# Second attention: the table of bias and mask added by VectorE as it takes the maxima, two heads' products at once, and other forms in the projection

## The chip, the cores and the metric

One Trainium2 chip, 8 cores, one program on each. Two cores share an element of the batch: both compute its attentions in full, and each writes half of its tokens at the end. The cores exchange nothing. The metric is the time of the slowest core in device microseconds, the median of several runs.

## The reference

```python
x = x + attn_a(layernorm(x))     # 16 heads of 8
x = x + ffn(layernorm(x))
x = x + attn_b(layernorm(x))     # the second attention, 16 heads of 64
x = x + ffn(layernorm(x))        # x: (4, 1024, 128) fp32
...
# attn_b
q = l2norm(xn @ Wq) * q_scale; k = l2norm(x @ Wk) * k_scale    # two null keys ahead of k
sim = q @ k.T * 8
sim = sim + slopes * -abs(jcol - irow)       # a bias by distance, a slope for each head
sim = where(jcol > irow, -max, sim)          # causal
out = softmax(sim) @ v                       # two null values ahead of v
return out.reshape(b, n, h * dh) @ Wout
```

## The kernel before

The stages follow each other: first attention, feed-forward, second attention, feed-forward. The second attention runs in two halves of 8 heads (`HALF`). Each half is a `project_b` and an `attend_b`; every engine has one instruction queue that it works through in order, and a block of one half begins on an engine as soon as that engine is through with the one before. Semaphores stand between engines, and the order inside a queue is written out by hand.

`project_b` goes over 8 tiles of 128 tokens. TensorE projects queries, keys and values into `psM0`, `psM1` and `psO`. ScalarE squares, VectorE sums the squares, ScalarE takes the root, VectorE clamps it at 1e-12 (L1517), inverts it (L1519) and scales queries and keys (L1527). Each operand is then split into a high and a low fp16 part: VectorE casts the keys (L1533), ScalarE the queries, GpSimd scales the queries (L1484) and subtracts (L1472, L1477). TensorE turns both parts; ScalarE, and for the last two tiles of keys VectorE (L1501), copies them to `qa` and `ka`. The sync queue (SP) moves parts between partitions: the high part of the queries to `qb`, the low part of the keys to `kb`, the high part of the keys to `kc` and over its own low part in `ka`. Rows of `qb`, `kb` and `kc` from 64 on hold the bias, split into fp16 parts.

`attend_b` needs the maximum of each query's scores ahead of the exponentials. `max_scores_b` has TensorE compute rough scores of one tile of 128 queries, from high parts and bias rows (91 rows, L1269), adds the mask of the diagonal block with an identity and `upper` (L1271), and puts them in `psM0` or `psM1` in turns; `take_max_b` has VectorE reduce them (L1299). One filling of a buffer is a use: k = 0 to 3 for query tiles 7 to 4, k = 4 for tiles 3 and 2, k = 5 for tiles 1 and 0 and the null keys. Then GpSimd splits the maxima into three fp16 parts (`maximum`), TensorE turns them (k = 6, L1258), VectorE copies them to `turned` (L1292), and SP stores them in rows 91 to 93 of `qb` (`store_max`, L1690). The scores of head n wait for that store (`m_loaded`). The uses for later heads are woven into the units of a head by a fixed table:

```python
EARLY = {6: [0], 7: [1], 8: [2]}           # for head n + 2
LATE = {0: [3], 1: [4], 2: [5], 6: [6]}    # for head n + 1
```

A head has 9 units of four 128x128 blocks of scores, keys by queries: two products each and the mask (L1608, L1609, L1612). ScalarE takes each exponential twice, in fp16 and fp32 (L1714), and GpSimd (units 0, 1, 5, 7) or VectorE (the others, L1791) subtracts for the low part. Three units later TensorE multiplies by the values (L1643 to L1645). VectorE divides by the sums (`divide_b`, L1317, L1319). `hi`, `lo` and `full` are rings of six units.

## Time and profile before

| | |
|---|---|
| median of 3 runs | 649.47 us (648.95 to 650.32) |
| profiled execution | 648.14 us |
| its span, slowest core (core 3) | 646.3 us; the cores 642.1 to 646.3 |
| busy in the span | PE 532.0 us (82%), DVE 481.9 (75%), ACT 418.4 (65%), POOL 303.7 (47%) |
| projection, first half | about 288 to 341 us |
| eight heads, first half | 347.4 to 442.6 us |

PE is TensorE, PEld its loading of weights, DVE VectorE, ACT ScalarE, POOL GpSimd, SP the queue that issues transfers. Times in a row count from the start of the span. A line number is one of the kernel before.

### The profile page before, as it was taken

How to read it: one execution, taken by the hardware profiler on the slowest of the kernel's cores; microseconds unless marked ns; L12 is line 12 of the kernel's file. 1: busy time of each engine (PE TensorE's matmuls, PEld its weight loads, DVE VectorE, ACT ScalarE, POOL GpSimd, SP SyncE). 2: the span in 40 equal slices, each digit the busy share in tenths (PEclk: the TensorE clock that was granted, in tenths of full speed). 3: DMA queues.
4: the chain of work that ended last, by engine and by line, in shares of the span. 5: the costliest groups of instructions: out<-in, count | busy, mean ns of one | idle time of the engine just before them, and what ended most of it. 6: DMA issues, size and time to landing. Idle time of an engine off the chain costs nothing. (4 is left out here: it accounts for less than half of the span.)

```text
span 646.3 us, 15783 instructions; the slowest of 8 cores (642.1 to 646.3 us)
## 1 busy us (share of the span) xinstructions
PE 532.0 (82%) x6254; PEld 325.3 (50%) x6254; DVE 481.9 (75%) x883; ACT 418.4 (65%) x793; POOL 303.7 (47%) x413
## 2 busy tenths in 40 slices
PE   3258998889889976968767899998768899999965
PEld 2112233233223334543335788885336788888844
DVE  5597898999896016759996788877996588886474
ACT  2503788888788924536853787788783578878641
POOL 4110455455546521605743656664671356656163
PEclk9655899999999979789955999999996999999997
DMA  4584101000000038004451000002245000000610
GB/s 112 160 141 128 62 6 36 3 3 2 2 8 2 2 117 274 2 8 78 85 108 38 2 3 4 3 4 59 49 74 107 2 3 4 3 4 2 194 68 17
DMA packets 28281, 32.01 MB, mean 50 GB/s; under 512 B 6317, under 2 KB 23863, under 8 KB 27455
## 3 DMA queue, kind: packets, MB, share of 16 engines
q1 hardware_dynamic: 28209, 31.01, 19.5%
q8 instruction: 51, 0.84, 0.5%
q14 instruction: 21, 0.17, 0.1%
HBM read 21.63 MB, written 1.84 MB: 36 GB/s over the span
## 5 line engine op out<-in xcount | busy, mean ns | idle before, releaser
L912 ACT ACTIVATE aa_prob<-aa_psS 128x512 f32<-128x512 f32 x256 | 139.6, 596 | 55.9 <-PE aa_psS L1027 53.9
L930 DVE TENSOR_REDUCE aa_mx<-aa_psM 128x2 f32<-128x1024 f32 x128 | 148.4, 1219 | 16.3 <-PE aa_psM L1034 15.4
L1714 ACT ACTIVATE tb_hi<-b_psS 128x512 f16<-128x512 f32 x144 | 87.8, 610 | 46.5 <-PE b_psS L1609 42.1
L1299 DVE TENSOR_REDUCE tb_nm<-b_psM 128x1 f32<-128x512 f32 (+7 forms) x128 | 91.9, 751 | 21.0 <-PE b_psM L1271 14.7
L1770 POOL TENSOR_TENSOR tb_lo<-tb_full,tb_hi 128x512 f16<-128x512 f32 x64 | 73.9, 1156 | 68.8 <-ACT tb_full L1714 68.2
L1034 PE MATMUL aa_psM<-aa_k,aa_q 48*128 48x512 bf16 x256 | 77.3, 432 | 23.7 <-DVE aa_mx L930 12.2
L870 POOL TENSOR_TENSOR aa_prob<-aa_prob,aa_near 128x256 f32<-128x256 f32 x64 | 46.7, 730 | 93.2 <-ACT aa_prob L912 93.0
L1608 PE MATMUL b_psS<-tb_qa,tb_ka 128*128 128x128 f16 x576 | 89.0, 222 | 0.5 <-ACT tb_full L1714 0.3
L1609 PE MATMUL b_psS<-tb_qb,tb_kb 94*128 94x128 f16 x576 | 88.8, 222 | 0.0
L1714 ACT ACTIVATE tb_full<-b_psS 128x512 f32<-128x512 f32 x144 | 88.0, 611 | 0.0
L1027 PE MATMUL aa_psS<-aa_q,aa_k 51*128 51x512 bf16 x256 | 81.5, 397 | 4.2 <-DMA aa_q<-aa_mT 4.2
L1643 PE MATMUL b_psO<-tb_v,tb_hi 128*128 128x65 f16 x576 | 66.5, 194 | 0.9 <-POOL tb_lo L1770 0.9
L1645 PE MATMUL b_psO<-tb_v,tb_lo 128*128 128x65 f16 x576 | 66.7, 193 | 0.0
L1644 PE MATMUL b_psO<-tb_v,tb_hi 128*128 128x64 f16 x576 | 66.4, 192 | 0.0
L1791 DVE TENSOR_TENSOR tb_lo<-tb_full,tb_hi 128x512 f16<-128x512 f32 x80 | 55.4, 705 | 13.2 <-ACT tb_full L1714 13.0
L1269 PE MATMUL b_psM<-tb_kc,tb_qb 91*128 91x512 f16 x192 | 54.9, 361 | 5.0 <-DVE tb_nm L1299 2.7
L1609 PEld LDWEIGHTS b_psS<-tb_qb,tb_kb 94*128 94x128 f16 x576 | 56.9, 99 | 0.0
L1608 PEld LDWEIGHTS b_psS<-tb_qa,tb_ka 128*128 128x128 f16 x576 | 55.6, 99 | 2.2 <-ACT tb_full L1714 0.6
L1643 PEld LDWEIGHTS b_psO<-tb_v,tb_hi 128*128 128x128 f16 x576 | 54.0, 98 | 4.6 <-ACT tb_full L1714 1.0
L1644 PEld LDWEIGHTS b_psO<-tb_v,tb_hi 128*128 128x128 f16 x576 | 53.0, 98 | 0.8 <-issue 0.3
L1645 PEld LDWEIGHTS b_psO<-tb_v,tb_lo 128*128 128x128 f16 x576 | 53.0, 97 | 0.0
L1091 PE MATMUL aa_psO<-aa_prob,aa_vst 128*32 128x256 f32 (+1 forms) x576 | 42.2, 376 | 1.3 <-ACT aa_oT L901 1.3
(255 smaller groups left out, 1097.5 us busy)
## 6 DMA issues: line engine op xcount, KB each, us to landing
tw<-in_tw_dram SPq DMA_DIRECT2D x2, 2048.0 KB, 13.7
perm<-in_perm_dram SPq DMA_DIRECT2D x1, 2048.0 KB, 11.2
tb_kb<-tb_ka SPq DMA_DIRECT2D x8, 256.0 KB, 4.9
tb_ka<-tb_ka SPq DMA_DIRECT2D x8, 256.0 KB, 3.9
tb_qa<-in_tw_dram SPq DMA_DIRECT2D x1, 2048.0 KB, 9.4
tb_ka<-in_tw_dram SPq DMA_DIRECT2D x1, 2048.0 KB, 16.6
parts<-pa_parts SPq DMA_DIRECT2D x6, 256.0 KB, 2.5
tb_qb<-tb_qa SPq DMA_DIRECT2D x6, 256.0 KB, 3.5
```

The source lines that it names most:

```text
L912: nc.scalar.activation(prob[:, kb % 4, h, half * 512:half * 512 + 512], psS[(at * 4 + 2 * half + h) % 3][:], ACT.Exp).then_inc(exp_done, 1)
L930: v.tensor_reduce(mx[:, tile % 2, :, tile // 2], psM[which][:].rearrange("p (h q) -> p h q", h=2), AX.X, ALU.max, negate=True).then_inc(us ...
L1027: mm.matmul(psS[at % 3][:], head(k, rows[h], i * 2 + h, kb * P, (kb + 1) * P), head(q, rows[h], i * 2 + h, half * 512, half * 512 + 512), ...
L1034: return mm.matmul(psM[which][:, h * 512:h * 512 + 512], head(q, qk_rows[h], p * 2 + h, qb * P, (qb + 1) * P), head(k, qk_rows[h], p * 2 + ...
L1299: ins = v.tensor_reduce(nm[:, q:q + 1], M[:, col:col + (q + 1) * P], AX.X, ALU.max, negate=True)
L1608: m.matmul(out, row("ka", P, n, *keys), row("qa", P, n, *queries), start=True, stop=False)
L1609: ins = m.matmul(out, row("kb", B_ROWS, n, *keys), row("qb", B_ROWS, n, *queries), start=False, stop=(q != kb))
L1643: m.matmul(out, hi[:, r, cols], v1, start=False, stop=False, skip_group_check=True)
L1644: m.matmul(out[:, 0:DB], hi[:, r, cols], v2, start=False, stop=False, skip_group_check=True)
L1645: ins = m.matmul(out, lo[:, r, cols], v1, start=False, stop=(q == kb), skip_group_check=True)
L1714: a.activation(to[:, r, :], psS[(par + u) % 2][:], ACT.Exp).then_inc(s["exp_done"], 1)
L1770: p.tensor_tensor(lo[:, r, :], full[:, r, :], hi[:, r, :], ALU.subtract).then_inc(s["lo_pool"], 1)
```

## The change

The bias and the mask leave TensorE's products for the maxima. A new input `b_dist`, made on the host with the other constants, holds for each head the bias by key in fp32 and -1e30 above the diagonal; the 512 KB of a head are loaded into one of three buffers (`dist`), three heads in the projection and the rest by `load_dist` from the queue of `store_max`. VectorE adds the table to the product in PSUM and takes the minimum of the negated sum in one instruction. The product now has 64 rows, the high parts alone; heads with odd numbers have them in partitions 64 to 127, so that from head 2 on a use serves two heads, one in `psM0` and one in `psM1`, with products of the lower and the upper rows of the array in turns. `kc`, `upper` and the copies and moves of rows that fed the maxima are gone. The uses have a new place in the heads. GpSimd and VectorE share the low parts anew (five of nine units on GpSimd), ScalarE writes two of the pieces that GpSimd copied. In the projection the clamp and the cast become a fused scaling, which for the high part of the keys reads PSUM again; every second copy of turned keys goes from ScalarE to VectorE; the moves between partitions go by heads of even and odd number.

```diff
+PROJECTED = [((0,), k) for k in range(3)]
+AT_ONCE = [((0,), k) for k in range(3, TURN + 1)] + [((1,), k) for k in range(3)]
+
+
+def uses_in(n, u):
+
+    found = [((1,), 3 + u)] if n == 0 and u < 3 else []
+    if u == (7 if n == 1 else 6) and n + 1 < HALF:
+        found.append(((n + 1,), TURN))
+    at = {4: 0, 6: 1, 8: 2, 10: 3, 12: 4, 13: 5} if n < 2 else {0: 0, 2: 1, 4: 2, 7: 3, 9: 4, 11: 5}
+    a, k = n // 2 * 2 + 2, at.get(n % 2 * UNITS + u)
+    if k is not None and a < HALF:
+        found.append(((a, a + 1), k))
+    return found
...
+def number_uses():
+
+    number, buffer, free, last = {}, {}, {}, [0, 0]
+    for heads, k in PROJECTED + AT_ONCE + [e for n in range(HALF) for u in range(UNITS) for e in uses_in(n, u)]:
+        for h in heads:
+            r = len(number)
+            b = h % 2 if len(heads) == 2 else r % 2
+            number[h, k], buffer[h, k], free[h, k] = r, b, last[b]
+            last[b] = r + 1
+    return number, buffer, free
+
+
+NUMBER, BUFFER, FREE = number_uses()
...
-LO_POOL = (0, 1, 5, 7)
+LO_POOL = ((0, 2, 4, 5, 7), (0, 2, 4, 6, 8))
+LO_DVE = [[u for u in range(UNITS) if u not in p] for p in LO_POOL]
+
+PARTS_BEFORE = (4, 6, 2, 4)
+NULL_BEHIND = (4, 6, 2, 4)
...
+        "dist": sb("dist", [P, 3, L], F32),
+        "nm": sb("nm", [P, 4, NT], F32), "rest": sb("rest", [P, NT], F32), "nmax": sb("nmax", [P, 2, NT], F32),
+        "null": sb("null", [P, 4, NT, NNULL], F32), "nullx": sb("nullx", [P, NT, NNULL], F32),
...
+def rows_of(h):
+
+    return slice(h % 2 * DB, h % 2 * DB + DB)
+
+def max_scores_b(nc, t, pe, hf, heads, k):
+
+    m, s = nc.tensor, t["sems_b"][hf]
+
+    if heads == (0,) and k == 0:
+
         pe.wait_ge(s["q_normed"], NT)
...
+    if heads == (0,) and k == 1:
+        pe.wait_ge(s["k_hi"], NT)
+    free = max(FREE[h, k] for h in heads)
+    if free:
+
+        pe.wait_ge(s["use_done"], free)
+    M = {h: t[f"psM{BUFFER[h, k]}"] for h in heads}
+    if k == TURN:
+
+        h = heads[0]
+        pe.wait_ge(s["null_parts"], h + 1)
+        m.transpose(M[h][:, 0:P // 2].bitcast(F16), t["turn"][:], t["identh"][:]).then_inc(s["use_ready"], 1)
         return
...
+    ends = {}
+    for q, col in (FIRST_TILES if heads[0] == 0 else MAX_TILES)[k]:
+
+        if heads == (0,):
+            pe.wait_ge(s["qa_done"], q + 1)
+            pe.wait_ge(s["ka_done"], q + 1)
         end = (q + 1) * P
         for a in range(0, end, 512):
             z = min(end, a + 512)
...
-        ins = m.matmul(M[:, col + q * P:col + end], t["identb"][:], t["upper"][:], start=False, stop=True)
...
-        ins = v.tensor_reduce(nm[:, q:q + 1], M[:, col:col + (q + 1) * P], AX.X, ALU.max, negate=True)
...
+            for h in heads:
+                ends[h] = m.matmul(M[h][:, col + a:col + z], t["qa"][rows_of(h), h, q * P:q * P + P],
+                                   t["ka"][rows_of(h), h, a:z], start=True, stop=True)
+    if k == TURN - 1:
+        if heads == (0,):
+
+            pe.wait_ge(s["rows"], 16 if hf else 32)
+            pe.wait_ge(s["q_hi_moved"], 16 * NT)
+        for h in heads:
+            for q in range(NT):
+                out = M[h][:, NULL_COL + q * NNULL:NULL_COL + (q + 1) * NNULL]
+                m.matmul(out, t["qa"][0:P, h, q * P:q * P + P], t["null_a"][:, hf * HALF + h, :], start=True, stop=False)
+                ends[h] = m.matmul(out, t["qb"][0:B_M, h, q * P:q * P + P],
+                                   t["null_b"][:, hf * HALF + h, :], start=False, stop=True)
+    for h in heads:
+        ends[h].then_inc(s["use_ready"], 1)
+
+def take_max_b(nc, t, dve, hf, heads, k):
+
+    v, s = nc.vector, t["sems_b"][hf]
+    dve.wait_ge(s["use_ready"], NUMBER[heads[-1], k] + 1)
+    for h in heads:
+        M = t[f"psM{BUFFER[h, k]}"]
+        nm, null, nmax = t["nm"][:, h % 4], t["null"][:, h % 4], t["nmax"][:, h % 2]
+        if k == TURN:
+
+            if h > 0:
+                dve.wait_ge(s["m_loaded"], h * 16)
+                dve.wait_ge(s["pv_done"], (h - 1) * UNITS + 3)
+            v.tensor_copy(t["turned"][:], M[:, 0:P // 2].bitcast(F16)).then_inc(s["use_done"], 1)
+            return
+        if k == 0:
+
+            dve.wait_ge(s[f"dist{h % 3}"], 16 * (h // 3) + 16)
+            if h >= 4:
+                dve.wait_ge(s["null_parts"], h - 3)
+        for q, col in (FIRST_TILES if heads[0] == 0 else MAX_TILES)[k]:
+            w = (q + 1) * P
+            ins = v.tensor_tensor_reduce(M[:, col:col + w], M[:, col:col + w], t["dist"][:, h % 3, L - w:L], -1.0, 3e38,
+                                         ALU.add, ALU.min, nm[:, q:q + 1])
+        if k < TURN - 1:
+            ins.then_inc(s["use_done"], 1)
+            continue
+        ns = M[:, NULL_COL:NULL_COL + NT * NNULL].rearrange("p (t n) -> p t n", n=NNULL)
+        v.tensor_reduce(nmax, ns, AX.X, ALU.max, negate=True).then_inc(s["nm_chain"], 1)
+        v.tensor_copy(null, ns).then_inc(s["use_done"], 1)
+    if k == TURN - 1:
+
+        dve.wait_ge(s["nm_chain"], heads[-1] + 1)
+        dve.wait_ge(s["use_done"], NUMBER[heads[-1], k] + 1)
+        for h in heads:
+            nm = t["nm"][:, h % 4]
+            v.tensor_tensor(nm, nm, t["nmax"][:, h % 2], ALU.min).then_inc(s["nm_ready"], 1)
 
...
-        sp.dma_start(t["kc"][DB:B_M, :, :], rows[0:B_M - DB]).then_inc(s["rows"], 16)
+        sp.dma_start(t["kb"][DB:B_ROWS, :, :], d["b_krows"][hf]).then_inc(s["rows"], 16)
+        if last:
+
+            sp.wait_ge(last["use_done"], len(NUMBER))
+        for h in range(3):
+            sp.dma_start(t["dist"][:, h], d["b_dist"][hf * HALF + h]).then_inc(s[f"dist{h}"], 16)
...
+            sp.wait_ge(s["k_lo_moved"], 32 * i + 32)
+            for par in range(2):
+                sp.dma_start(heads_of("ka", rows_of(1 - par), par, cols), heads_of("ka", rows_of(par), par, cols))\
+                  .then_inc(s["k_hi_doubled"], 16)
...
-            if i < NT // 2 - 1:
-                sp.wait_ge(s["qa_done"], 2 * i + 2)
-                sp.dma_start(t["qb"][0:DB, :, cols], t["qa"][0:DB, :, cols]).then_inc(s[f"rows{i}"], 16)
+            sp.wait_ge(s["qa_done"], 2 * i + 2)
+            for par in range(2):
+                sp.dma_start(heads_of("qb", rows_of(0), par, cols), heads_of("qa", rows_of(par), par, cols))\
+                  .then_inc(s["q_hi_moved"], 16)
             if i > 0:
                 double(i - 1)
             sp.wait_ge(s["ka_done"], 2 * i + 2)
-            if i < NT // 2 - 1:
-                sp.dma_start(t["kc"][0:DB, :, cols], t["ka"][0:DB, :, cols]).then_inc(s[f"rows{i}"], 16)
-            sp.dma_start(t["kb"][0:DB, :, cols], t["ka"][DB:P, :, cols]).then_inc(s["k_lo_moved"], 16)
+            for par in range(2):
+                sp.dma_start(heads_of("kb", rows_of(0), par, cols), heads_of("ka", rows_of(1 - par), par, cols))\
+                  .then_inc(s["k_lo_moved"], 16)
...
-            if 3 <= i <= NT:
+            if 3 <= i <= NT and i % 2:
...
+        def scaled_rows(to, i, j, name):
+
+            v.scalar_tensor_tensor(out=to, in0=rn[:, i % 2, j].unsqueeze(2).broadcast_to([P, HALF, DB]), scalar=1e12,
+                                   in1=ps[j][i % 2][:], op0=ALU.min, op1=ALU.mult).then_inc(s[name], 1)
...
+            if i >= 4 and i % 2 == 0:
+                take_turned(i - 3)
             dve.wait_ge(s["rooted"], i + 1)
-            v.tensor_scalar(root[:, i % 2], root[:, i % 2], 1e-12, None, ALU.max).then_inc(s["rn"], 1)
-            dve.wait_ge(s["rn"], i * 2 + 1)
             v.reciprocal(rn[:, i % 2], root[:, i % 2]).then_inc(s["rn"], 1)
-            dve.wait_ge(s["rn"], i * 2 + 2)
+            dve.wait_ge(s["rn"], i + 1)
             for j, (to, name) in enumerate(((qn, "q_normed"), (kn, "k_normed"))):
                 if j == 0 and i >= 2:
 
                     dve.wait_ge(s["q_scaled"], i - 1)
                 if j == 1 and i >= 2:
                     dve.wait_ge(s["k_lo"], i - 1)
-                v.tensor_tensor(to[:, i % 2], ps[j][i % 2][:],
-                                rn[:, i % 2, j].unsqueeze(2).broadcast_to([P, HALF, DB]), ALU.mult)\
-                 .then_inc(s[name], 1)
+                scaled_rows(to[:, i % 2], i, j, name)
             dve.wait_ge(s["k_normed"], i + 1)
             if i >= 2:
                 dve.wait_ge(s["ka_turned"], i - 1)
-            v.tensor_copy(kp[:, i % 2, :, 0, :], kn[:, i % 2]).then_inc(s["k_hi"], 1)
+            scaled_rows(k_high[:, i % 2, :, 0, :], i, 1, "k_hi")
...
+        def load_dist(h):
+
+            sp.wait_ge(s["use_done"], NUMBER[h - 3, TURN - 1] + 1)
+            sp.dma_start(t["dist"][:, h % 3], d["b_dist"][hf * HALF + h]).then_inc(s[f"dist{h % 3}"], 16)
+
         for n in range(HALF):
             store_max(n)
+            for h in {0: (3, 4), 1: (5, 6), 3: (7,)}.get(n, ()):
+                load_dist(h)
...
+            w = NT * NNULL
+            for to in (turn[:, T_P1:T_P1 + w], turn[:, T_P1B:T_P1B + w]):
+                a.activation(to, nullx[:].rearrange("p t n -> p (t n)"), ACT.Exp)
...
-            run(p.tensor_copy(turn[:, T_P1:T_P1 + w], nullp[:]))
-            run(p.tensor_copy(turn[:, T_P1B:T_P1B + w], turn[:, T_P1:T_P1 + w]))
...
+    dist = np.broadcast_to((slopes[:, None] * (key - (NT - 1) * P))[:, None, :], (HB, P, L)).astype(np.float32)
+    dist[:, :, (NT - 1) * P:][:, np.arange(P)[None, :] > np.arange(P)[:, None]] = -1e30
```

## Rows read from the trace of the kernel before

**Rows 1.** Busy us by engine (instructions), granted clock, DMA share and GB/s, two stretches.
```profile
405.65:417.72 12.07, 11.34 (x227) 10.22 (x227) 10.28 (x22) 9.55 (x21) 7.42 (x13) 1.00 0.02 4
429.80:439.48 9.68, 8.99 (x200) 8.67 (x200) 5.41 (x10) 9.02 (x20) 4.95 (x6) 1.00 0.01 3
```
**Rows 2.** Timeline: start, length, engine; first store, first scores, last exponential of the half.
```profile
344.63 0.79 SPq L1690 DMA_DIRECT2D tb_qb<-tb_turned  x1
347.36 0.31 PE L1608 MATMUL b_psS<-tb_qa,tb_ka 128*128 128x128 f16 x1
...
441.88 0.68 ACT L1714 ACTIVATE tb_full<-b_psS 128x512 f32<-128x512 f32 x1
```
**Rows 3.** Timeline of VectorE and GpSimd in the projection, the first row from its start.
```profile
293.15 0.18 DVE L1517 TENSOR_SCALAR tb_root<-tb_root 128x16 f32<-128x16 f32 x1 [0.28 <-ACT tb_root L1456]
...
307.30 1.15 POOL L1477 TENSOR_TENSOR tb_hi<-tb_full,tb_hi 128x512 f16<-128x512 f32 x1
307.82 0.67 DVE L1517 TENSOR_SCALAR tb_root<-tb_root 128x16 f32<-128x16 f32 x1
308.52 0.25 DVE L1519 RECIPROCAL tb_rn<-tb_root 128x16 f32<-128x16 f32 x1
308.80 1.29 DVE L1527 TENSOR_TENSOR tb_full<-b_psM,tb_rn 128x512 f32<-128x512 f32 x2
...
310.13 1.00 DVE L1533 CAST tb_lo<-tb_full 128x512 f16<-128x512 f32 x1
311.05 1.27 DVE L1511 TENSOR_REDUCE tb_ss<-tb_sq 128x8 f32<-128x512 f32 x2
...
312.83 0.67 DVE L1517 TENSOR_SCALAR tb_root<-tb_root 128x16 f32<-128x16 f32 x1
```
**Rows 4.** Timeline of VectorE in the projection's tail.
```profile
330.22 1.00 DVE L1533 CAST tb_lo<-tb_full 128x512 f16<-128x512 f32 x1
331.14 0.68 DVE L1501 COPY tb_ka<-b_psS 128x1024 f16<-128x1024 f16 x1
...
341.70 0.17 DVE L1308 TENSOR_TENSOR tb_nm<-tb_nm,tb_nmax 128x8 f32<-128x8 f32 x1
```
**Rows 5.** Timeline of VectorE in a middle head.
```profile
407.09 1.23 DVE L1299 TENSOR_REDUCE tb_nm<-b_psM 128x1 f32<-128x1024 f32 x1 [0.34 <-PE b_psM L1271]
408.23 0.68 DVE L1791 TENSOR_TENSOR tb_lo<-tb_full,tb_hi 128x512 f16<-128x512 f32 x1
408.83 1.95 DVE L1299 TENSOR_REDUCE tb_nm<-b_psM 128x1 f32<-128x896 f32 x2
...
414.34 0.17 DVE L1304 TENSOR_REDUCE tb_nmax<-b_psM 128x8 f32<-128x16 f32 x1
...
414.77 0.18 DVE L1317 RECIPROCAL tb_rsum<-b_psO 128x4 f32<-128x4 f32 x1
```
**Rows 6.** Timeline of TensorE in a middle head; in brackets its idle time and the releaser.
```profile
406.28 0.22 PE L1258 MATMUL b_psM<-wb_identh,tb_turn 128*128 128x128 f16 x1 [0.73 <-POOL tb_turn L1761]
```
**Rows 7.** Timeline of TensorE in the first attention; 51*128 and 128*32 are rows*columns used.
```profile
151.44 0.39 PE L1027 MATMUL aa_psS<-aa_q,aa_k 51*128 51x512 bf16 x1
151.45 0.60 PE L1034 MATMUL aa_psM<-aa_k,aa_q 48*128 48x512 bf16 x2
151.67 0.38 PE L1027 MATMUL aa_psS<-aa_q,aa_k 51*128 51x512 bf16 x1
151.98 0.64 PE L1091 MATMUL aa_psO<-aa_prob,wb_big 128*32 128x256 f32 x8
152.55 0.39 PE L1027 MATMUL aa_psS<-aa_q,aa_k 51*128 51x512 bf16 x1
```
**Rows 8.** One line's instructions on VectorE: count, ns least/median/most.
```profile
L441 DVE SCALAR_TENSOR_TENSOR f_mw<-tb_qa,f_g,f_mw x14: 337/358/542, 624.1 to 628.3; 128x128 f32<-128x128 f32 x14
L441 DVE SCALAR_TENSOR_TENSOR f_mw<-tb_ka,f_g,f_mw x14: 405/535/875, 629.9 to 636.3; 128x192 f32<-128x192 f32 x14
```
**Rows 9.** Transfers by tensor: size and median us from issue to landing.
```profile
wb_big<-in_wq_dram SPq DMA_DIRECT2D x1, 512.0 KB, 17.3
```

181 lines of the change are left out of this document (55 added, 126 removed).

## The prediction

> **What bounds the kernel now.** Read first the busy time of each engine over one head of the second attention, and over the last one [rows 1]. In a middle head TensorE is busy 11.34 of 12.07 us and VectorE 10.28, ScalarE 9.55, GpSimd 7.42. In the stretch that has no maxima to find for a later head, TensorE needs 8.99 of 9.68 and VectorE 5.41. So the middle heads are TensorE's, VectorE is close behind, and the maxima cost 2.4 us a head in time. Then the timeline, for the length of the stage: the first half's scores start at 347.36 and the last exponential starts at 441.88 and lasts some 0.6, so eight heads take 95.1 us [rows 2]. The second half runs the same code. In the projection VectorE's timeline repeats itself after 312.83 - 307.82 = 5.01 us with hardly a gap, so there VectorE is the bound [rows 3].
>
> **Projection, per tile of 128 tokens.** Gone is the clamp of the roots, 0.70 from its start to the next, though it handles 16 elements: the same clamp took 0.18 where GpSimd stood still, and here it ends at 308.49, with GpSimd's subtraction (307.30 and 1.15 long) [rows 3]. Gone is the cast, 0.92 from start to start [rows 3]. In its place the high part of the key is scaled again from PSUM; the nearest row is the scaling of one operand, (310.13 - 308.80)/2, less the wait at the end, about 0.60 [rows 3]. Moved to VectorE is every second copy of turned keys, 0.6 each, 0.30 a tile, by its neighbours of 1024 elements [rows 4]. Sum: 5.01 - 0.70 - 0.92 + 0.60 + 0.30 = 4.29, a gain of 0.72. If the new reciprocal, which now begins as early as the clamp did, waited for GpSimd in its place, half of that would go. I take 0.60 for seven and a half intervals in each half: 9 us in all. Bounds: 0 (another engine's chain keeps the 5.01) and 11. Two edits are taken as free under that VectorE time: the copies of `kc` are gone, the moves between partitions are twice as many and half as large on the sync queue, which has 10 us for each group of six.
>
> **Tail of the projection, and head 0.** From the last cast to the last step of head 0's maxima VectorE needs 341.87 - 330.22 = 11.7 us [rows 4]. Four copies of rows, each half a turned copy's partitions and at most its 0.68, and the waits for the rows go, one more turned copy comes in. Less the two small GpSimd copies ahead of the transpose, I count 2 us in the first half and 1 in the second, where the output product of the first half stands between: 3 us. Bounds: 0 (the moves of the last keys, two after each other, become the last to land) and 5.
>
> **Maxima on VectorE.** The price of one reduction, start to start: 1024 elements 1.14 (408.23 - 407.09), 896 and 768 together 1.95 long with the pipe's end [rows 5]; that is about 1.04 ns for an element and 0.07 us for the instruction, or 5.35 us for the 4608 elements of a head, and 0.43 for the small steps after the last (414.77 - 414.34). The fused add and minimum is in no row. Low bound: the same 5.35. High bound: as if it were two passes, an addition and a reduction, 10.7. I take the low one and 0.1 us for each instruction, since a second input from SBUF costs the neighbouring two-input operations nothing (the low parts go from 408.23 to 408.83, 0.60 for 512) [rows 5]. For scalar_tensor_tensor the fastest of 192 elements took 405 ns and of 128 took 337 [rows 8]: 68 ns for 64 elements, 1.06 ns each, with two inputs from SBUF and an fp32 scalar. The Trainium skill (Vector Engine (DVE) Microarchitecture Reference, Points that are easy to get wrong) says that this shape runs at half speed with two fp32 sources in SBUF; the rows here differ from it.
>
> **Maxima on TensorE.** A head now has 36 tiles x 128 columns, 1.92 us at the 2.4 GHz of a granted clock of 1.00, and 8 mask products of 128 columns, some 0.06 each. Two heads sharing the array halve the 1.92, and the masks (0.48) go: 1.44 less. That sharing works is seen in the first attention, where scores and maxima of 512 columns start in pairs, one pair 0.23 after the other [rows 7]. But each use by 64 rows stands between products by 128 rows. In the first attention such a change of form shows as 151.98 - 151.67 - 0.21 = 0.10 one way and about 0.12 the other [rows 7]. Twelve changes for a pair of heads are 1.3 us, 0.66 a head. The Trainium skill (TensorEngine Tiling (Array Packing), Key Properties) says that a change of the tiling form drains TensorE; the trace agrees, and its price is the row's. TensorE also waited 0.73 for GpSimd ahead of the transpose [rows 6]; the new order finds the maxima of both heads earlier and lets ScalarE write two of the pieces, so I take that wait as gone, except in head 1, where it is part of the stall below.
>
> **Heads, in order.** The uses of a pair lie unevenly: four in an even head (26 tiles for each head of the pair), two in an odd one; heads 6 and 7 have none. VectorE's other work for a head (low parts, divisions, turned copy) is 3.8: the 5.41 of the stretch without maxima [rows 1], less one low part (0.68) that goes to GpSimd, less 0.09 for each of ten operations that now run back to back. Head 0, with one division fewer: 15 tiles of head 1 (2.35 + 0.43), 21 tiles twice (6.0), 3.2 = 12.0, and 1.1 for eleven fused instructions: 13.1. Heads 2 and 4: 7.5 + 3.8 + 0.8 = 12.1. Odd heads have 9.3 and 7.8 on VectorE, so TensorE decides. Without maxima it needs 8.4 a head: 11.34 [rows 1] less 1.92, 0.48 and an estimated 0.5 for the short products of the null keys; the 8.99 of the other stretch is its upper bound. To that come an odd head's columns, changes of form and the null keys of both heads: 0.79 + 0.66 + 1.0 makes 10.8 for head 1, 0.53 + 0.44 + 1.0 makes 10.3 for heads 3 and 5. Head 6: 9.7, as the stretch without maxima now [rows 1]; head 7: 9.3, an estimate, since no head comes behind it.
>
> **A new wait at head 2.** `load_dist(5)` and `load_dist(6)`, 1 MB, are issued when the maxima of the first pair are done, and `store_max(2)` stands behind them in the one sync queue; head 2's scores, all of TensorE's queue behind them, wait for it. Today the little store takes at most 347.36 - 344.63 = 2.7 us to land [rows 2]. The 512 KB of `wq`, issued behind 4 MB, landed only after 17.3 us [rows 9]: transfers go in order, at about 4 us for 1 MB. The store is issued some 2 to 3 us after the tables. I take 2 us in each half; bounds 0 and 5.
>
> Sum for a half: 13.1 + 10.8 + 2 + 12.1 + 10.3 + 12.1 + 10.3 + 9.7 + 9.3 = 89.7, against 95.1: 5.4 us, 11 for both. In all 9 + 3 + 11 = 23. The profiled execution took 648.1 (a span of 646.3 and 1.8 around it), so 625; the median of the runs shown stands 1.3 above it, so 626.
>
> **Rivals.**
> (a) The fused operation is slow (two cycles for an element, in place in PSUM). Then VectorE has 20.4, 14, 18.8, 11, 18.8, 11 us in heads 0 to 5, 18 more than now in each half, and head 0's and 1's first maxima 6 more in each tail: 649.5 + 36 + 12 - 9 = 688. It decides from about 1.6 us for 1024 elements (1.14 now): there the 23 us are eaten. For it: writing back to the bank that is read is in no row. Against: every row of VectorE with one or two fp32 inputs runs at one element a cycle. The page named above would make it so for two SBUF inputs, and here one lies in PSUM. Chance 0.13.
> (b) Everything fits: the fused instruction costs what the reduction did, the ring of six lets even and odd heads share, no stall; heads of 10.3: gain of 12.8 a half, 612. Chance 0.16.
> (c) The store at head 2, or the tables themselves, are late by 5 or 6 us: 633. Chance 0.12.
> (d) The projection keeps its 5.0 us, since the chain GpSimd, ScalarE, GpSimd sets it: 634. For it: GpSimd has three operations a tile, the one shown 1.15 long [rows 3], and two of them sit on the way to the transposes. Against: VectorE shows hardly a gap, so it, not they, is late today. Chance 0.09.
> (e) A change of the array's form costs 0.5 us in this pattern, as the pipe must run empty: 644. Chance 0.05.
> Forecast (618 to 634): 0.45. A lower granted clock at the start of the heads (it is slow there today too) is within its width.
>
> **How the numbers follow.** Likeliest 626; the range 608 to 642 leaves out (a), (e) and the rest beyond (b). A change of 0.2% (1.3 us) is about what a measurement of this kernel can tell. Faster 0.83, within it 0.04, slower 0.13.
>
> **What would show it.** VectorE's fused 128x1024 at 1.2 to 1.35 us; the projection's period at 4.3 to 4.5; heads 0, 2 and 4 at 12 to 13 us with VectorE over 90% busy, odd ones near 10.3, and TensorE's wait for the store at head 2. The forecast is wrong if the 1024 is above 1.6, if the even heads wait for something other than VectorE, or if TensorE stands still around each shared use.

## The result and the profile after

The changed kernel takes 657.0 us (median of six runs, 652.7 to 675.8) where the kernel before takes 649.6 (648.9 to 650.3). The ratio is 1.009, 95% interval 1.006 to 1.012: slower by nearly 1%, and the forecast was 626. The profiled execution took 653.6 us, 5.5 more than that of before, with a span of 651.8 on its slowest core (646.3 before). The 675.8 is an execution in which one die ran at a lower granted clock; the ratios leave such executions out.

Where those 5.5 us arise is read from VectorE's reciprocals, one for each tile of the projection, and from ScalarE's first and last exponential of each half. The kernel before, VectorE's timeline and then ScalarE's (start and length in us):

```profile
293.37 0.25 DVE L1519 RECIPROCAL tb_rn<-tb_root 128x16 f32<-128x16 f32 x1
...
328.61 0.25 DVE L1519 RECIPROCAL tb_rn<-tb_root 128x16 f32<-128x16 f32 x1
...
446.53 0.25 DVE L1519 RECIPROCAL tb_rn<-tb_root 128x16 f32<-128x16 f32 x1
...
482.73 0.25 DVE L1519 RECIPROCAL tb_rn<-tb_root 128x16 f32<-128x16 f32 x1
...
348.67 0.60 ACT L1714 ACTIVATE tb_hi<-b_psS 128x512 f16<-128x512 f32 x1 [6.26 <-PE b_psS L1609]
...
441.38 0.68 ACT L1714 ACTIVATE tb_hi<-b_psS 128x512 f16<-128x512 f32 x1
...
509.15 0.60 ACT L1714 ACTIVATE tb_hi<-b_psS 128x512 f16<-128x512 f32 x1 [5.03 <-PE b_psS L1609]
...
600.87 0.68 ACT L1714 ACTIVATE tb_hi<-b_psS 128x512 f16<-128x512 f32 x1
```

The same lines of the changed kernel, with some reciprocals between:

```profile
293.50 0.25 DVE L1580 RECIPROCAL tb_rn<-tb_root 128x16 f32<-128x16 f32 x1 [0.28 <-ACT tb_root L1519]
...
302.08 0.24 DVE L1580 RECIPROCAL tb_rn<-tb_root 128x16 f32<-128x16 f32 x1
306.07 0.24 DVE L1580 RECIPROCAL tb_rn<-tb_root 128x16 f32<-128x16 f32 x1
310.66 0.25 DVE L1580 RECIPROCAL tb_rn<-tb_root 128x16 f32<-128x16 f32 x1
...
324.15 0.25 DVE L1580 RECIPROCAL tb_rn<-tb_root 128x16 f32<-128x16 f32 x1
...
449.30 0.24 DVE L1580 RECIPROCAL tb_rn<-tb_root 128x16 f32<-128x16 f32 x1
...
480.48 0.25 DVE L1580 RECIPROCAL tb_rn<-tb_root 128x16 f32<-128x16 f32 x1
...
343.33 0.60 ACT L1765 ACTIVATE tb_hi<-b_psS 128x512 f16<-128x512 f32 x1 [5.57 <-PE b_psS L1651]
...
444.34 0.69 ACT L1765 ACTIVATE tb_hi<-b_psS 128x512 f16<-128x512 f32 x1
...
508.27 0.60 ACT L1765 ACTIVATE tb_hi<-b_psS 128x512 f16<-128x512 f32 x1 [5.18 <-PE b_psS L1651]
...
605.87 0.68 ACT L1765 ACTIVATE tb_hi<-b_psS 128x512 f16<-128x512 f32 x1
```

| stretch, both halves together | before | after | difference | forecast |
|---|---|---|---|---|
| seven intervals of the projection | 35.24 + 36.20 | 30.65 + 31.18 | -9.6 | -9 |
| last reciprocal to first exponential (the tail) | 20.06 + 26.42 | 19.18 + 27.79 | +0.5 | -3 |
| first to last exponential (the heads) | 92.71 + 91.72 | 101.01 + 97.60 | +14.2 | -11 |
| the rest (start, between the halves, end) | | | +0.4 | 0 |

So the projection gave what was forecast, and the heads lost 14 us in place of winning 11. The windows of the second half, where the granted clock is 1.00 but for head 1, show each head from its first exponential to the next head's: heads 0 to 3 of the changed kernel.

```profile
core 7: us, PE busy (x) PEld busy (x) DVE busy (x) ACT busy (x) POOL busy (x), PEclk, DMA share, GB/s
508.27:522.41 14.14, 11.15 (x196) 8.28 (x196) 13.24 (x34) 9.83 (x22) 7.79 (x11) 1.00 0.12 39
522.41:538.28 15.87, 12.53 (x236) 10.80 (x234) 11.79 (x39) 9.89 (x21) 7.05 (x11) 0.89 0.22 69
538.28:550.67 12.39, 10.82 (x209) 8.64 (x209) 11.15 (x24) 9.68 (x21) 7.75 (x12) 1.00 0.01 3
550.67:563.46 12.79, 10.59 (x233) 9.36 (x231) 9.17 (x32) 9.46 (x23) 7.12 (x11) 1.00 0.14 45
```

Head 1 has 0.89 here. TensorE stands for 1.83 us until 529.08 in it, and its granted clock, 1.00 before, is at 0.64, 0.50 and 0.72 in the three stretches of 1.5 us from 530.5 to 535. Seven of the eight cores have 0.89 in this head. On core 4, with a wait at the same place, the clock stays up, and the head takes 15.01 us:

```profile
520.51:535.52 15.01, 10.98 (x236) 9.31 (x234) 11.93 (x39) 9.67 (x22) 7.07 (x11) 1.00 0.24 72
```

Against the middle head of before, where TensorE was busy 11.34 of 12.07 us [rows 1], TensorE's work is smaller now (10.8 and 10.6), VectorE's is 11.15 in an even and 9.17 in an odd head, and yet both heads are longer: no engine is full. Who stopped whom stands in the waits of head 3 (the first half's, 388.09 to 400.83; us in total, times, longest) and in the timelines of heads 1 and 3:

```profile
PE b_psS L1650 <- DMA tb_qb<-tb_turned: 1.0, 1, 1.0
...
DVE b_psM L1344 <- PE b_psM L1317: 0.8, 1, 0.8
```

```profile
365.94 0.34 PE L1306 MATMUL b_psM<-tb_ka,tb_qa 64*128 64x256 f16 x4 [1.83 <-DVE tb_nm L1344]
...
372.54 0.22 PE L1294 MATMUL b_psM<-wb_identh,tb_turn 128*128 128x128 f16 x1 [1.09 <-POOL tb_turn L1813]
...
374.92 0.23 PE L1650 MATMUL b_psS<-tb_qa,tb_ka 128*128 128x128 f16 x1 [0.84 <-DMA tb_qb<-tb_turned]
...
391.34 0.34 PE L1306 MATMUL b_psM<-tb_ka,tb_qa 64*128 64x256 f16 x4 [0.97 <-DVE tb_nm L1344]
...
368.13 2.26 SPq L1738 DMA_DIRECT2D tb_dist<-in_b_dist_dram  x2
373.05 0.72 SPq L1731 DMA_DIRECT2D tb_qb<-tb_turned  x1
...
372.79 0.22 DVE L1335 COPY tb_turned<-b_psM 128x128 f16<-128x128 f16 x1 [2.17 <-PE b_psM L1294]
...
376.27 1.23 DVE L1344 CUSTOM_DVE_ANT_0 b_psM<-b_psM,tb_dist 128x1024 f32<-128x1024 f32 x1 [2.21 <-PE b_psM L1306]
...
392.60 0.43 DVE L1344 CUSTOM_DVE_ANT_0 b_psM<-b_psM,tb_dist 128x256 f32<-128x256 f32 x1 [0.77 <-PE b_psM L1317]
```

TensorE stands for VectorE (1.83, 0.97), and VectorE then stands for TensorE (0.77, 2.21). A shared use writes the buffers of both heads, so it can begin only when VectorE is through with both, and VectorE has nothing to read until it is done: the two buffers no longer alternate. The fused operation itself is as cheap as was hoped (last numbers: us in total and mean ns):

```profile
L1344 DVE CUSTOM_DVE_ANT_0 b_psM<-b_psM,tb_dist 128x1024 f32<-128x1024 f32 x16 | 19.5, 1248 | 14.5 <-PE b_psM L1306 14.5
```

### The profile page after: what moved, and what is told of

Same layout as the page of the kernel before. It is cut to its first block and busy times, and to the rows that moved or that the text cites. A ratio compares the mean times of both kernels' runs of the same rounds, so it can differ in the third digit from the quotient of the medians.

```text
span 651.8 us, 15594 instructions; the slowest of 8 cores (648.1 to 651.8 us)
## 1 busy us (share of the span) xinstructions
PE 530.3 (81%) x6126; PEld 312.3 (48%) x6126; DVE 466.8 (72%) x977; ACT 414.2 (64%) x819; POOL 305.6 (47%) x397
## 5 line engine op out<-in xcount | busy, mean ns | idle before, releaser
L1822 POOL TENSOR_TENSOR tb_lo<-tb_full,tb_hi 128x512 f16<-128x512 f32 x80 | 94.7, 1185 | 79.5 <-ACT tb_full L1765 79.2
L1344 DVE CUSTOM_DVE_ANT_0 b_psM<-b_psM,tb_dist 128x512 f32<-128x512 f32 (+7 forms) x128 | 94.3, 783 | 24.0 <-PE b_psM L1306 18.4
L1650 PE MATMUL b_psS<-tb_qa,tb_ka 128*128 128x128 f16 x576 | 92.5, 227 | 6.5 <-DMA tb_qb<-tb_turned 5.9
L1651 PE MATMUL b_psS<-tb_qb,tb_kb 94*128 94x128 f16 x576 | 92.5, 227 | 0.0
L1843 DVE TENSOR_TENSOR tb_lo<-tb_full,tb_hi 128x512 f16<-128x512 f32 x64 | 51.7, 808 | 26.8 <-ACT tb_full L1765 26.2
L1684 PE MATMUL b_psO<-tb_v,tb_hi 128*128 128x65 f16 x576 | 69.3, 197 | 1.6 <-POOL tb_lo L1822 1.1
L1686 PE MATMUL b_psO<-tb_v,tb_lo 128*128 128x65 f16 x576 | 68.9, 196 | 0.0
L1685 PE MATMUL b_psO<-tb_v,tb_hi 128*128 128x64 f16 x576 | 68.8, 195 | 0.0
L1684 PEld LDWEIGHTS b_psO<-tb_v,tb_hi 128*128 128x128 f16 x576 | 54.8, 100 | 13.4 <-issue 5.8
L1685 PEld LDWEIGHTS b_psO<-tb_v,tb_hi 128*128 128x128 f16 x576 | 54.6, 100 | 1.0 <-issue 0.3
L1306 PE MATMUL b_psM<-tb_ka,tb_qa 64*128 64x512 f16 (+1 forms) x192 | 35.4, 368 | 18.0 <-DVE tb_nm L1344 16.2
## 6 DMA issues: line engine op xcount, KB each, us to landing
tb_qa<-in_tw_dram SPq DMA_DIRECT2D x1, 2048.0 KB, 10.3
```

The source lines that it names most:

```text
L1344: ins = v.tensor_tensor_reduce(M[:, col:col + w], M[:, col:col + w], t["dist"][:, h % 3, L - w:L], -1.0, 3e38, ALU.add, ALU.min, nm[:, q:q ...
L1650: m.matmul(out, row("ka", P, n, *keys), row("qa", P, n, *queries), start=True, stop=False)
L1651: ins = m.matmul(out, row("kb", B_ROWS, n, *keys), row("qb", B_ROWS, n, *queries), start=False, stop=(q != kb))
L1684: m.matmul(out, hi[:, r, cols], v1, start=False, stop=False, skip_group_check=True)
L1685: m.matmul(out[:, 0:DB], hi[:, r, cols], v2, start=False, stop=False, skip_group_check=True)
L1686: ins = m.matmul(out, lo[:, r, cols], v1, start=False, stop=(q == kb), skip_group_check=True)
```

## The experiments

Each kernel ran beside the kernel before on the same chip, and the ratios are to that. The chip of the first twelve kernels ran the kernel before in 654 to 657 us at best, that of `pairs_later`, `sooner` and `best3` in 647. The changed kernel, again, took 1.0103 of it (1.003 to 1.018):

> The changed kernel once more, beside the others on the same chip: 1.009 times the kernel before (1.006 to 1.012) if its ratio does not depend on the chip.

Windows and gaps below are taken where the granted clock is 1.00, mostly in the second half, so that heads can be compared over chips; where it is lower, the text says so.

**One head at a time.** The timetable of the kernel before, uses of single heads in alternating buffers:

```diff
 def uses_in(n, u):
+    late, early = {0: 3, 1: 4, 2: 5, 6: TURN}, {6: 0, 7: 1, 8: 2}
+    found = [((n + 1,), late[u])] if u in late else []
+    if u in early:
+        found.append(((n + 2,), early[u]))
...
-    a, k = n // 2 * 2 + 2, at.get(n % 2 * UNITS + u)
-    if k is not None and a < HALF:
-        found.append(((a, a + 1), k))
...
```

The edit also moves GpSimd's small steps and loads the table of head n + 3 behind the store of head n.

> The changed kernel with the uses of the maxima taken one head at a time, by the kernel before's timetable (uses 3 to 5 of the next head in units 0 to 2, the transpose in unit 6, uses 0 to 2 of the head after that in units 6 to 8), so the two buffers alternate and no products share the array; the table of head n+3 is loaded behind the store of head n. All else stays. Theory 1 (a pair takes both buffers, so TensorE and VectorE stop for each other): heads 1 to 5, now 15.9 to 16.4 and 12.4 to 12.8 us, come to 11.2 to 11.8, head 0 to 12.5 to 13.5; the profiled time goes from 653.6 to 626 to 636. Theory 2 (VectorE simply has too much work with the fused operation): the same work, so no gain, 648 to 656. Theory 3 (sharing the array is what TensorE needs): each head costs 0.96 us more on TensorE, 660 to 668.

Ratio 0.999 (0.994 to 1.004). In the second half heads 0 and 1 take 13.09 and 12.12 us (14.14 and 15.87), heads 2 to 5 12.01 to 12.13. A window of `single`, one middle head:

```profile
534.59:546.63 12.04, 12.00 (x220) 9.31 (x220) 10.45 (x30) 9.74 (x21) 8.20 (x12) 1.00 0.23 73
```

The waits are gone and TensorE is full. Theory 1 holds for the waits, but 12.05 is above its 11.2 to 11.8: I had put TensorE's need too low. Theory 2 fell. The cost that theory 3 named did arrive, for TensorE is busy 12.00 us here and 10.82 and 10.59 in heads 2 and 3 of the changed kernel; but the waits that went away paid for it.

**Uses farther apart, and the transpose alone.**

```diff
-    if u == (7 if n == 1 else 6) and n + 1 < HALF:
+    if u == (7 if n % 2 else 6) and n + 1 < HALF:
...
-    at = {4: 0, 6: 1, 8: 2, 10: 3, 12: 4, 13: 5} if n < 2 else {0: 0, 2: 1, 4: 2, 7: 3, 9: 4, 11: 5}
+    at = {4: 0, 6: 1, 8: 2, 10: 3, 12: 4, 13: 5} if n < 2 else {0: 0, 3: 1, 5: 2, 8: 3, 10: 4, 12: 5}
...
```

GpSimd's small steps move with the transpose.

> The changed kernel with the shared uses of heads 4 to 7 spread over units 0, 3, 5, 8 and 1, 3 of the next head instead of 0, 2, 4, 7 and 0, 2; the transpose of an even head goes from unit 6 to 7 and its small steps one unit later. Heads 0 and 1 are as in the changed kernel. Theory 1 (the two engines stop for each other since both buffers are taken, and uses farther apart give the other one time): heads 2 to 5 lose 0.5 to 1.2 us each, 644 to 650 in the profiled run. Theory 2 (VectorE's work is the bound in even heads): 651 to 655. Rival: the later transpose exposes the store of the maxima, 1 us at two places of each half, which eats the gain: 651 to 656.

Ratio 1.020 (1.009 to 1.031), outside every case I had written: even heads 13.1, odd ones 14.2. The transpose of maxima is a use too, and now it stood right behind a shared one. Among the waits from 386.11 to 413.45 of `spread` is this one:

```profile
PE b_psM L1294 <- DVE tb_nm L1344: 1.8, 1, 1.8
```

The transpose alone (`early_turn`):

```diff
-    if u == (7 if n == 1 else 6) and n + 1 < HALF:
+    if u == (7 if n == 1 else 5 if n % 2 else 6) and n + 1 < HALF:
```

> The changed kernel with one edit: in heads 3 and 5 the transpose of the next head's maxima stands in unit 5 instead of 6. The trace shows 2.9 us from the turned copy to the first exponential of the next head, and a gap of 2.1 between the last two exponentials there. If the store's latency is what ends that gap: 1 us less at each of four places, 649 to 651. If the transpose then waits for GpSimd and ScalarE instead, TensorE's queue stands there: 653 to 656.

Ratio 1.007 (1.001 to 1.012), and head 3 at 12.72 for 12.74: nothing. The gap at the end of the head went from 2.14 to 1.06 us, and a new one opened in unit 5 (0.95 to 2.08), where TensorE waits for GpSimd:

```profile
393.60 0.22 PE L1294 MATMUL b_psM<-wb_identh,tb_turn 128*128 128x128 f16 x1 [1.16 <-POOL tb_turn L1813]
```

So the wait for the store was the end of a chain (last use, null keys, GpSimd's steps, transpose, copy, store, scores), and an earlier transpose moved the wait along it and took none of it away.

**The uses sooner.**

```diff
-    if u == (7 if n == 1 else 6) and n + 1 < HALF:
+    if u == (7 if n == 1 else 5 if n % 2 else 6) and n + 1 < HALF:
...
-    at = {4: 0, 6: 1, 8: 2, 10: 3, 12: 4, 13: 5} if n < 2 else {0: 0, 2: 1, 4: 2, 7: 3, 9: 4, 11: 5}
+    at = {4: 0, 6: 1, 8: 2, 10: 3, 12: 4, 13: 5} if n < 2 else {0: 0, 2: 1, 4: 2, 7: 3, 8: 4, 9: 5}
```

> The changed kernel with the last two shared uses of a later pair moved from units 0 and 2 of the odd head to unit 8 of the even head and unit 0 of the odd one, the small steps of GpSimd and ScalarE two units earlier there and the transpose in unit 5 for 6. In 'early_turn' the transpose alone moved, and TensorE waited 1.16 us for GpSimd there in place of 1.0 for the store: the chain from the last use to the next head's first scores has a fixed length. If that chain sets the odd heads: heads 3 and 5 fall from 12.75 to 11.5 to 12.0 us. If the uses that now stand closer cost as much as it gives: within 0.3 us for the two heads together.

Ratio 1.024 (1.019 to 1.028). The end of the odd head is free of its gap (1.06), and in the first half, at a granted clock of 1.00, this head falls to 11.97 us as I had written. But the even head before it rises to 13.82, where the changed kernel has 12.39 and 12.74: 0.7 us lost on the two. Three shared uses in a row cost it a gap of 2.40 us and one of 3.64. In the second half these heads take 26.9 us together for 25.2, but there head 3 runs at a granted clock of 0.87. The chain and the bunching are both real, and in these runs one was bought with the other.

**Heads 0 and 1.**

```diff
-    if u == (7 if n == 1 else 6) and n + 1 < HALF:
+    if u == 6 and n + 1 < HALF:
...
+    if n < 2:
+        alone = {3: (2, 0), 4: (2, 1), 5: (2, 2), 7: (2, 3), 8: (2, 4), 9: (2, 5),
+                 10: (3, 0), 11: (3, 1), 12: (3, 2), 13: (3, 3), 14: (3, 4), 16: (3, 5)}.get(n * UNITS + u)
+        return found + ([((alone[0],), alone[1])] if alone else [])
```

> The changed kernel, but in heads 0 and 1 of each half the maxima of heads 2 and 3 are found one head at a time: head 2 in units 3, 4, 5, 7, 8 and 0, then head 3 in units 1 to 5 and 7, the transpose of head 2 in unit 6, and the table of head 6 is loaded behind the store of head 2. Shared uses begin with heads 4 and 5. In the changed kernel heads 0 and 1 take 14.1 and 15.9 us at full clock, for 25.0 us of VectorE's work, and head 2 can't start before the maxima of head 3 are done too. If that order is the cause: head 1 falls to 12 to 13 us, 3 to 4 us less in each half, nothing elsewhere; ratio from 1.010 to 0.998 to 1.003. If VectorE's amount of work in these heads is the cause: no more than 1 us a half.

Ratio 1.006 (1.001 to 1.010). The two windows of heads 0 and 1 in its second half:

```profile
503.16:516.67 13.51, 12.33 (x188) 8.41 (x188) 12.96 (x36) 9.99 (x21) 7.39 (x11) 1.00 0.13 42
516.67:529.85 13.18, 12.75 (x239) 9.79 (x240) 11.74 (x37) 9.94 (x21) 6.08 (x11) 1.00 0.14 41
```

26.7 us in place of 30.0, with the same 24.7 us of VectorE's work (25.0). Head 1 did not fall to 12 us, and the ratio lies above the 1.003 that I had written. The edit changed three things at once: head 2's maxima now come ahead of head 3's, the uses of these heads are single ones in alternating buffers, and a table is loaded later. Two more numbers for the same two heads part the 3.3 us. Core 4 of the changed kernel, with the clock at 1.00 throughout, takes 29.1 us, so the fall of the clock is 0.9. `unpaired` below, which keeps the order but gives each head of a use its own wait, takes 28.3 (13.97 and 14.30), so the joint wait for two buffers is another 0.9, and about 1.6 is left for the order and the table's place. The other heads are as in the changed kernel. In the first half the gain was less, as head 0 ran longer there (17.1).

**Two heads behind each other in the changed timetable.**

```diff
+    if len(heads) == 2:
+        for h in heads:
+            max_scores_b(nc, t, pe, hf, (h,), k)
+        return
```

> The changed kernel with its own timetable, but the two heads of a shared use go one behind the other: first all products of the even head into its buffer, then those of the odd one, each with its own wait and its own signal, so they no longer share the array, and a buffer is filled again as soon as VectorE is done with that head. Theory 1 with TensorE's need of 12.05 us a head: the waits go and the sharing's gain with them, heads 2 to 5 at 12.1 to 12.8, within 1% of the changed kernel. If the sharing were worth its 1.35 us a head and the waits nothing: heads of 13.5 to 14, 2% slower. If the waits are nearly all: heads of 12.05 and heads 0 and 1 at 13, 1 to 1.5% faster.

Ratio 0.992 (0.984 to 1.000): heads 2 to 5 at 12.13 to 12.23 for 12.38 to 12.79, head 1 at 14.3. I had written that the two heads no longer share the array, and the trace shows that in part they still do. The products of the even head use the lower rows of the array and those of the odd head the upper ones, and where both buffers are free they still start in pairs: 26 of the 48 products that the uses have in heads 2 to 5 start within 0.01 us of another. Four products of 512 columns take 0.55 us up to the next product here, and 0.86 with 128 rows (`unpaired_full`, the second timeline):

```profile
529.08 0.61 PE L1310 MATMUL b_psM<-tb_ka,tb_qa 64*128 64x512 f16 x4
529.63 0.20 PE L1692 MATMUL b_psO<-tb_v,tb_hi 128*128 128x65 f16 x1
```

```profile
528.18 1.03 PE L1311 MATMUL b_psM<-tb_ka,tb_qa 128*128 128x512 f16 x4
529.04 0.19 PE L1693 MATMUL b_psO<-tb_v,tb_hi 128*128 128x65 f16 x1
```

What `unpaired` takes away in full is the joint wait for both buffers and the joint signal. Without them the kernel is faster, though the array is shared by only about half of the products.

**Shared array and alternating buffers.**

```diff
+PIECES = [[(7, 0, 512, 0)], [(7, 512, 1024, 0)], [(6, 0, 512, 0)], [(5, 0, 512, 0)], [(4, 0, 512, 0)], [(3, 0, 512, 0)],
+          [(6, 512, 896, 0), (4, 512, 640, 384)], [(5, 512, 768, 0), (1, 0, 256, 256)], [(2, 0, 384, 0), (0, 0, 128, 384)], []]
...
+                out = M[:, h % 2 * 512 + col:h % 2 * 512 + col + z - a]
```

> The changed kernel with the products of two heads still sharing the array, but a shared use now takes one buffer and not both: each head has 512 columns of it, and the tiles of 1024 to 640 columns are cut in two pieces. So nine uses of 512 columns and one of the null keys alternate between the two buffers; VectorE gets four more fused instructions and one small minimum for each head (0.5 us). Uses stand in units 0, 1, 3, 4, 5, 7, 8 and 0, 2 (in heads 0 and 1 in 3, 4, 5, 7, 8, 0, 1, 2, 3). Theory 1 (TensorE and VectorE stop for each other since a pair holds both buffers): with single heads TensorE needed 12.05 us a head, 98% busy; shared it needs 10.7, VectorE 10.8, so heads 2 to 5 take 11.0 to 11.6 us (12.4 and 12.75 in the changed kernel), heads 0 and 1 26 to 28 (30 to 32), and the time is 2 to 3.5% below the changed kernel's. Theory 2 (the sum of VectorE's work or the order of the small steps is the bound): heads of 12.2 or more, less than 1% gained.

Ratio 0.999 (0.992 to 1.007). Heads 2 to 5 take 12.0 to 12.1 us, less than in the changed kernel, but not 11.0 to 11.6, and heads 0 and 1 take 29.6 for the 26 to 28 written: here theory 1 promised too much. The smaller buffers make nine shared uses of a pair out of six, seven of them in the even head in place of four. TensorE is busy 11.46 us there for 10.82, and three more changes of form at 0.20 are that 0.6; in the odd head, at 10.54, nothing is added. TensorE also waits 1.1 us for the store at the head's end again. The rest is open. Its timeline around one shared use gives the price of the form:

```profile
536.60 0.22 PE L1703 MATMUL b_psS<-tb_qb,tb_kb 94*128 94x128 f16 x1
536.75 0.39 PE L1308 MATMUL b_psM<-tb_ka,tb_qa 64*128 64x512 f16 x2
537.07 0.20 PE L1736 MATMUL b_psO<-tb_v,tb_hi 128*128 128x65 f16 x1
```

From the last product of scores to the first of the values 0.47 us, where the scores follow each other by 0.06 and 512 columns take 0.21: 0.20 for the two changes.

**All 128 rows.** In `single`, and in `unpaired`, the products inside the heads take the high and the low part of the query:

```diff
+                rows = rows_of(h) if (heads, k) in PROJECTED + AT_ONCE else slice(0, P)
-                ends[h] = m.matmul(M[h][:, col + a:col + z], t["qa"][rows_of(h), h, q * P:q * P + P],
-                                   t["ka"][rows_of(h), h, a:z], start=True, stop=True)
+                ends[h] = m.matmul(M[h][:, col + a:col + z], t["qa"][rows, h, q * P:q * P + P],
+                                   t["ka"][rows, h, a:z], start=True, stop=True)
```

> The kernel 'single' (one head at a time, timetable of the kernel before) with one edit: the products of the maxima within the heads take all 128 rows of the array (high and low part of the query against the doubled high part of the key) in place of 64, so the array's form does not change around a use. In 'single' TensorE was 99.5% busy at 12.05 us a head, and the trace shows 0.2 us around each use that is not columns. If that is the change of form, six uses a head cost 1.2 us: heads 1 to 5 fall to 10.8 to 11.3 us, and the time from the ratio of 0.999 to 0.975 to 0.985. If it is something else that two kinds of products share (a weight load that waits), the heads stay within 0.2 us of 12.05. If VectorE is the next bound: 11.3 to 11.7.

> The kernel 'unpaired' (timetable of the changed kernel, two heads one behind the other) with the same edit, 128 rows for the products of the maxima within the heads. The uses still come two at a time in six of eighteen units. If the form changes are the loss there too: heads 2 to 5 from 12.14 and 12.23 to 11.0 to 11.4 us. If the lumped uses are (VectorE needs 2 us and more where a unit has 1, and the units between are ScalarE's at 0.96): no more than 0.5 us a head, 11.7 to 12.1, while 'full_rows' gains 0.8 or more.

`full_rows`: 0.969 (0.966 to 0.971); `unpaired_full`: 0.992 (0.989 to 0.996), the ratio of `unpaired`. A window of each, first `full_rows`, then `unpaired_full`, an even head:

```profile
523.68:534.71 11.03, 10.79 (x220) 9.70 (x219) 10.00 (x28) 9.74 (x22) 8.43 (x12) 1.00 0.21 61
```

```profile
528.38:540.57 12.19, 11.57 (x209) 9.51 (x208) 11.16 (x24) 9.66 (x21) 7.52 (x12) 1.00 0.01 3
```

TensorE's busy time falls from 12.00 to 10.79 for six uses, 0.20 a use, as in `halves`. The same edit in the bunched timetable gives nothing in time, but there it does two things, as it also ends the sharing of the array that `unpaired` still had: TensorE's busy time barely moves. `unpaired_full` against `full_rows` is free of that mixture. TensorE's products and VectorE's instructions are the same, and the timetable is not: where the uses stand, with the transpose, the small steps and the tables that go with them. It is worth 1.2 us in an even head (12.19 and 11.03) and 0.7 in an odd one (12.13 and 11.39). The gaps from each unit's first exponential to the next show where (us, head 2 of the second half):

| unit | 0 | 1 | 2 | 3 | 4 | 5 | 6 | 7 | 8 | sum |
|---|---|---|---|---|---|---|---|---|---|---|
| changed kernel | 1.53 | 0.97 | 2.18 | 0.97 | 1.86 | 1.00 | 1.54 | 1.37 | 0.97 | 12.39 |
| unpaired_full | 1.75 | 0.97 | 1.72 | 0.96 | 1.75 | 1.00 | 1.64 | 1.43 | 0.97 | 12.19 |
| full_rows | 1.16 | 1.29 | 1.46 | 0.97 | 1.27 | 0.95 | 1.39 | 1.27 | 1.27 | 11.03 |

No unit is shorter than 0.95: ScalarE's two exponentials start 0.48 after each other. VectorE's fused operations for the two heads of a use take up to 2 x 1.17 = 2.3 us, which runs over into the unit behind. The gaps fit this reading: with two score buffers ScalarE can't run ahead, so a long unit is not paid back by the short one after it. One head's use in each of two units fits under what they need anyway; two heads' in every second unit doesn't. No run had more score buffers, so this is argued and not shown. In the odd head 0.8 us of the difference are the gap at its end, 2.1 for 1.27, where the chain to the store ends.

**The projection alone.** The kernel before, with the three fused scalings and without clamp and cast:

```diff
-            v.tensor_scalar(root[:, i % 2], root[:, i % 2], 1e-12, None, ALU.max).then_inc(s["rn"], 1)
...
+                scaled_rows(to[:, i % 2], i, j, name)
...
-            v.tensor_copy(kp[:, i % 2, :, 0, :], kn[:, i % 2]).then_inc(s["k_hi"], 1)
+            scaled_rows(kp[:, i % 2, :, 0, :], i, 1, "k_hi")
```

> The kernel before with one part of the change alone: in the projection the clamp and the cast are gone, the three scalings are one fused operation each, no turned copy moves to VectorE and all the rest stays. The changed kernel's projection is 4.6 and 5.0 us shorter over seven intervals. If VectorE's instructions are all of it: 5.01 less 0.70 less 0.92 and 0.64 more make a period of about 4.0, 7 us less in each half, 634 to 637. If GpSimd's and ScalarE's chain stops it at the 4.4 that the changed kernel has: 639 to 641. If the projection's gain is given back in the tail: 645 or more.

Ratio 0.981 (0.972 to 0.990), 643 for 654 us at best. From its timeline on VectorE:

```profile
299.25 0.24 DVE L1522 RECIPROCAL tb_rn<-tb_root 128x16 f32<-128x16 f32 x1
303.24 0.24 DVE L1522 RECIPROCAL tb_rn<-tb_root 128x16 f32<-128x16 f32 x1
307.22 0.24 DVE L1522 RECIPROCAL tb_rn<-tb_root 128x16 f32<-128x16 f32 x1
```

3.99 us in nearly every interval, the sum written beforehand (4.0). The changed kernel has 3.99 where no turned copy stands and 4.59 or 4.45 where one does: 30.65 us for the seven intervals, where these have 28.53, so the moved copies cost 2.1 us in this half.

**The clock in the tail.** In the first half of the changed kernel TensorE's granted clock is at its lower level from before the first scores on:

```profile
343.00:348.00 5.00, 5.00 (x46) 2.86 (x45) 2.98 (x10) 3.19 (x6) 1.15 (x1) 0.50 0.17 68
348.00:353.00 5.00, 5.00 (x55) 3.90 (x53) 3.27 (x11) 2.56 (x8) 3.40 (x8) 0.50 0.33 108
353.00:359.30 6.30, 5.47 (x105) 4.38 (x104) 5.51 (x13) 4.28 (x9) 3.37 (x3) 0.97 0.00 1
```

```diff
+        nc.tensor.matmul(t["psO0"][:, 0:512], t["identh"][:],
+                         t["v2"][:, 0].rearrange("p h e -> p (h e)"), start=True, stop=True)
```

> The changed kernel with 44 idle products of 512 columns on TensorE in the first half only, between the last transposes of the projection and the first scores, into a PSUM bank that nobody uses then. In the changed kernel TensorE has a granted clock of 0.50 from 326 to 352 us, and head 0 takes 15.9 us in the first half and 14.1 in the second, where the clock is back at 1.00 before it starts. If what TensorE does in the tail decides the clock: head 0 of the first half comes to 14.1 to 14.5, and the time falls by 2 to 4 us. If the clock stays low all the same: nothing, or up to 2 us more for products that delay the transposes.

There are 41 of them, not 44. Ratio 1.014 (1.006 to 1.023). The clock answers: from 330 to 345 us it is at 0.81 for the 0.50 to 0.70 of the changed kernel on that chip, whose later heads of the first half also ran at about 0.81, and head 0 takes 13.4 us for 16.1. But the first exponential comes at 347.45 for 342.38, since the products stand in the one queue of TensorE that also feeds VectorE.

**A version that beats both.** `best` and `best3` start from `full_rows`; both give the turned copies back to ScalarE, and `best` alone also changes `LO_POOL`, so that VectorE has the low parts of units 3, 4, 5 and 8, and puts GpSimd's small steps later:

```diff
-            if 3 <= i <= NT and i % 2:
+            if 3 <= i <= NT:
...
-            if i >= 4 and i % 2 == 0:
-                take_turned(i - 3)
...
-LO_POOL = ((0, 2, 4, 5, 7), (0, 2, 4, 6, 8))
+LO_POOL = ((0, 1, 2, 6, 7), (0, 1, 2, 6, 7))
```

> 'full_rows' with two more edits: in the projection every turned copy of the keys but the last two is ScalarE's again, as in the kernel before (in 'scale_only' the projection's period was 3.98 us in every interval, in the changed kernel 3.98 and 4.6 in turn), and VectorE takes the low parts of units 3, 4, 5 and 8, where it has no maxima, GpSimd those of 0, 1, 2, 6 and 7. Expected: 2.5 us less in each projection, and 0 to 0.3 us less a head; ratio 0.962 to 0.975 of the kernel before, below the 0.981 of 'scale_only'. If ScalarE's chain then stops the projection: no gain there.

> 'best' with six idle products of 512 columns on TensorE in the first half, just ahead of the first transpose of maxima, where TensorE waits 2 us for GpSimd. In 'filler' 44 such products kept the clock up and head 0 took 13.4 us for 16.0, but the first scores came 5 us later. If six in the idle place are enough to bring the clock back before the scores: 1 to 3 us less than 'best'. If they are not: the same within 1 us.

> 'full_rows' with the turned copies of the keys back on ScalarE, without the other edit of 'best' (there VectorE's and GpSimd's shares of the low parts changed, and a head took 11.48 us at full clock for 11.2 in 'full_rows'). Expected: the projection of 'best' (3.99 us a period) and the heads of 'full_rows', 3 to 5 us below 'full_rows', ratio 0.957 to 0.964 of the kernel before. If each moved copy's 0.6 us comes back in the tail: the ratio of 'full_rows', 0.969.

`best` 0.962 (0.954 to 0.969), `best_fill` 0.964 (0.963 to 0.966; six products did nothing for head 0, 12.8 us for 12.7), `best3` 0.963 (0.958 to 0.968). `best3` ran on another chip, with 624.7 us as its median (621.5 at the least) for 649.9. Its interval meets that of `full_rows` (0.966 to 0.971), so what the copies given back are worth in the whole is not clear of the noise. Its heads are those of `full_rows` (11.03 and 11.39 us), those of `best` are 11.48: GpSimd had three low parts one behind the other (3.59 us) ahead of its small steps, and unit 6 takes 1.88 us for 1.39. Two of its heads:

```profile
507.10:518.13 11.03, 10.79 (x220) 9.70 (x219) 10.00 (x28) 9.74 (x22) 8.42 (x12) 1.00 0.22 59
518.13:529.52 11.39, 10.92 (x220) 9.70 (x219) 10.53 (x30) 9.74 (x22) 6.41 (x11) 1.00 0.11 42
```

## Why the prediction was wrong, step by step

- **Projection, right.** Gain 9 forecast, 9.6 measured; the clamp's and the cast's prices held in `scale_only`. Rival (d) fell. That a turned copy on VectorE costs 0.6 was in the sum; that the period without it would be 3.99, and the move itself a loss, was not drawn from it.
- **Tail, wrong in size: 3 us of gain forecast, 0.5 lost.** Head 0's maxima are complete at 336.83 for 341.70 [rows 4], 12.68 us after the last reciprocal for 13.09: 0.4 gained and not 2. VectorE waits 1.20 us there, at 328.24, for TensorE's transposes, which run at the lower clock. Another wait of 1.99 us comes behind the maxima, at the turned copy, where TensorE itself had stood 2.84 us for GpSimd's small steps. From the last reciprocal to the first exponential the first half gains 0.9 us where 2 were forecast, and the second loses 1.4 where a gain of 1 was. In the second half TensorE is busy throughout from 490 to 505 us, at a granted clock of 0.50, 0.82 and 1.00 in its three 5 us windows, with the output product of the first half: its queue sets that tail, and VectorE's lighter work changes nothing.
- **The fused operation, right.** 1248 ns for 1024 elements, 1.15 to 1.19 from start to start; forecast 1.2 to 1.35. Rival (a) fell. VectorE's busy time of 13.24 us in head 0 (forecast 13.1) follows from it.
- **Change of form, right.** 0.22 us for each shared use forecast, 0.20 measured twice. The Trainium skill (TensorEngine Tiling (Array Packing), Key Properties) says that switching the tiling form drains TensorE. `full_rows` against `single` agrees: 12.00 us of busy time down to 10.79. Rival (e) fell. The forecast missed what follows: by single heads, six such uses cost 1.2 us a head, and products of 128 rows need neither the change nor the masks.
- **Heads, in order: the step that failed.** "Odd heads have 9.3 and 7.8 on VectorE, so TensorE decides" took for each head the larger of two engines' sums. TensorE's sum was nearly right (10.59 us in head 3, forecast 10.3). VectorE's was too low (9.17, forecast 7.8; the 0.1 for each fused instruction that the even heads were given is missing from it, and with it the sum is 8.6), as in head 1 (11.79, forecast 9.3). Yet neither sum explains the 12.79 us that head 3 took. A sum bounds a head only if each engine can go on while the other is late, and a shared use that waits for both buffers forbids that. `unpaired` shows it: without the joint wait heads 2 to 5 take 12.13 to 12.23 us, though part of the sharing goes too. With single heads in turns (`single`) TensorE is busy 12.00 of 12.04. `unpaired_full` against `full_rows` shows that the timetable, two heads' uses in six units of eighteen, costs 0.7 to 1.2 us a head. Even heads were near the forecast (12.39 for 12.1), partly by luck, since it had VectorE as their bound and VectorE is busy 11.15 of these 12.39. Against the forecast in the second half head 0 is 1.0 us longer, head 1 with its stall 3.1, heads 3 and 5 2.5 each, heads 2 and 4 0.3 each; heads 6 and 7 together are over 1 shorter.
- **Head 1: 15.87 us for 10.8 and a stall of 2.** The stall came, by another mechanism. The store was not held up by the tables: these were issued at 368.13, the turned copy ended at 373.01, and the store was issued at 373.05. The transpose itself was late, since the maxima of head 3 stood ahead of it, with 5 us of VectorE's work. `pairs_later` gets 3.3 us of heads 0 and 1 back: about 1.6 by the order with the table's place, 0.9 by single uses, and 0.9 as the clock stays at 1.00. Rival (c) had the size of a late head 2, and the wrong cause.
- **The clock, thought to be "within its width".** Head 0 of the first half ran at 0.68 in the mean (0.85 before), 15.94 us for 14.14 in the second half: 1.8 us. The clock also fell later, where the forecast had it full: head 1 has 0.90 in the first half (16.43 us) and 0.89 in the second (15.87, for 15.01 on the core where it stayed at 1.00), and head 5 of the first half has 0.88 (13.84 us, for 12.75 at 1.00 in the second). These three are about 3 us more, and in the second half of `single` every one of heads 1 to 5 has 1.00. What sets such a fall off is open, since on that one core the clock stayed up behind a wait as long. The scores begin 5.3 us earlier than before, but the clock comes back at about 353 us in both kernels (worked out from 5 us windows, 0.72 in the mean from 350 to 355 before and 0.66 after), so most of these 5 us were run at half speed. `filler` shows that it depends on what TensorE does in the tail.

Open: how much of heads 3 and 5 belongs to the chain and how much to the bunching, since each experiment traded one for the other; what the shared array is worth by itself, since no run changed it alone; and why `halves`, free of the double buffer, stayed at 12.0 in its odd heads, with TensorE busy 10.54. A kernel without the store, which would have told the chain apart, was not tried.

## What to carry to other kernels

Before two operands' work is joined into one step, ask what the step holds while it runs: if it takes both of two buffers, producer and consumer alternate instead of overlapping, and the gain on paper has to pay for that. Sum the engines' work by the smallest stretch over which they are coupled (here a unit of 1 us with two score buffers), not by the head: the time is the sum of the largest in each. And find the edit in a bundle that carries the gain: three scalings in the projection were worth 2%, products of 128 rows in the old timetable 3% (`full_rows` against `single`), and the heads with the shared uses lost more than the projection gave.

## What the runs showed of the hardware

- The fused add and minimum with an accumulator, from PSUM and SBUF and back to PSUM, takes 332 ns for 128 elements and 1248 for 1024, 1.02 ns for each more, and the reading of its accumulator (142 ns) lies under the next instruction.
- The granted clock of the first half rose no earlier though the scores began earlier. It was 0.50, the lower of the two levels, after a tail in which TensorE was busy 2.13 of 5 us (335 to 340). With idle products in that place it was at 0.81, the same as in the heads behind.
- In a head with the clock at 1.00, TensorE stood for 1.83 us, and its granted clock went to 0.64, 0.50 and 0.72 in three stretches of 1.5 us behind that and back to 1.00: 15.87 us for the head, 15.01 on the core where the clock stayed up.
- Products of 64 rows share the array also when they are issued as two of the lower rows and then two of the upper: four of 512 columns took 0.55 us with the change of form, and 0.86 with 128 rows.
- VectorE's low parts of 512 elements took 808 ns in the mean where 705 before, one of them 1.28 us while GpSimd ran its own; no run told that apart.
